# A two-layer graph network on one core: the first eight groups of layer 0 from raw rows of x, one program block up to the end of layer 0, and x loaded from two DMA queues

## The edit

The three phases up to the end of layer 0 become one block, in which each engine runs the parts one after the other and waits on semaphores alone. GpSimd starts with gathering raw rows of x (96 values) for the 4,096 edges of groups 0 to 7, by an index list that is loaded for it; the gathers of T0 begin with group 8, after T0 is stored and the eight raw groups have been asked for. TensorE transposes the raw rows and multiplies them by W and the source attention vectors, ScalarE copies the result to `got_x`, which the first eight groups of layer 0 read in place of the ring. The casts of the source and destination numbers go from GpSimd to VectorE, as does the copy of W transposed from ScalarE. x is loaded in three pieces instead of four (cut at windows 4 and 12 of 25), the middle one from ScalarE's queue, and small loads change places. The accumulator of layer 1 shares its place with the raw rows, so it is cleared by VectorE at the end of layer 0.

```diff
+        for n, (a, b) in enumerate(x_cuts):
+            if n % 2 == 0:
+                load_x(sp, n, a, b)
...
+    def scalar(act):
+        act.dma_start(idx_0[:, :, :], d.src[0:RING * GE].rearrange("(g p j) -> p g j", p=P, j=QUAD)).then_inc(idx_0_in, 16)
...
+        for n, (a, b) in enumerate(x_cuts):
+            if n % 2:
+                load_x(act, n, a, b)
...
+        for g in range(RING + 1):
+            if g < RING:
+                turned(z.NXG + g, GE)
+            if g > 0:
+                act.wait_ge(h_done, z.NXG + g)
+                act.activation(s.got_x[:, g - 1, :, :].rearrange("p j c -> p (j c)"),
+                               ps_h[(z.NXG + g - 1) % PAR][:, 0:QUAD * ACC0], ACT.Copy).then_inc(s.x_kept, 1)
...
+        def turn_raw(g):
+
+            lot = z.NXG + g
+            pe.wait_ge(s.gathered[g], 16 * QUAD)
+            pe.wait_ge(s.xt_copied, lot - PAR + 1)
+            for j in range(QUAD):
+                ins = pe.transpose(ps_x[lot % PAR][0:D, j * P:(j + 1) * P], s.raw_x[:, g, j, :], s.ident[:, :])
+            ins.then_inc(x_turned, 1)
...
-            @block.gpsimd
-            def _(pool):
-                pool.memset(zero_rows[:, :], 0.0).then_inc(zero_set, 1)
-                pool.wait_ge(src_in, 16 * (len(spans) + 1))
-                for k in range(2):
-                    pool.tensor_copy(src_f[:, k, :], src_i[:, k, :]).then_inc(src_made, 1)
...
-                pool.memset(s.acc[1][:, :], 0.0).then_inc(ones_set, 1)
...
+    def gpsimd(pool):
+        pool.memset(zero_rows[:, :], 0.0).then_inc(zero_set, 1)
+        pool.wait_ge(idx_0_in, 16)
+        for g in range(RING):
+            for j in range(QUAD):
+                pool.indirect_dma_start(s.raw_x[:, g, j, :], None, d.x,
+                                        bass.IndirectOffsetOnAxis(ap=idx_0[:, g, j:j + 1], axis=0)).then_inc(s.gathered[g], 16)
...
+    def gpsimd(pool):
+        pool.wait_ge(s.prep, 8)
+        pool.wait_ge(s.idx_copied, 2)
+        pool.wait_ge(s.mx_done, 1)
+        pool.wait_ge(s.t0_stored, 16 * s.t0_parts)
...
+            for g in range(RING, z.G):
+                if g < 2 * RING:
+                    pool.wait_ge(s.x_kept, g - RING + 1)
+                pool.wait_ge(msg_done, base + (g + 1 if g >= 2 * RING else g - RING + 1))
...
+                early = isinstance(it, int) and it == 0
+                rows = s.got_x[:, k, :, :] if early else got[:, k, :, :]
...
+        dve.memset(s.acc[1][0:ACC1, :], 0.0).then_inc(s.ones_set, 1)
```

More of the change, by code:

```diff
@@ L277, in _ @@
                     act.activation(rel_16[:, k, :].rearrange("t (j p) -> t j p", j=QUAD),
-                                   rel_f[:, k, :].rearrange("t (p j) -> t j p", j=QUAD), ACT.Copy).then_inc(rel_16_made, 1)
-                act.wait_ge(rel_16_made, 2)
-                act.dma_start(d.REL.rearrange("(k t) e -> t k e", k=2), rel_16[:, :, :]).then_inc(rel_stored, 16)
-                for k in range(2):
-                    act.wait_ge(rel_turned, k + 1)
-                    act.activation(s.rel[:, k * z.GP:(k + 1) * z.GP, :].rearrange("p g j -> p j g"),
-                                   ps_r[:, 0:QUAD * z.GP].rearrange("p (j g) -> p j g", j=QUAD),
-                                   ACT.Copy).then_inc(rel_copied, 1)
@@ new lines, in scalar @@
+                                   rel_f[:, k, :].rearrange("t (p j) -> t j p", j=QUAD), ACT.Copy).then_inc(s.rel_16_made, 1)
+                act.wait_ge(s.rel_16_made, 2)
+                act.dma_start(d.REL.rearrange("(k t) e -> t k e", k=2), rel_16[:, :, :]).then_inc(s.rel_stored, 16)
+            if g in (RING // 2, RING - 2):
+                k = int(g == RING - 2)
+                act.wait_ge(s.rel_turned, k + 1)
+                act.activation(s.rel[:, k * z.GP:(k + 1) * z.GP, :].rearrange("p g j -> p j g"),
+                               ps_r[:, 0:QUAD * z.GP].rearrange("p (j g) -> p j g", j=QUAD),
+                               ACT.Copy).then_inc(s.rel_copied, 1)
@@ new lines, in tensor, with turn, multiply, lanes @@
+    def tensor(pe):
+        def turn(g):
+            if g >= PAR:
+                pe.wait_ge(s.xt_copied, g - PAR + 1)
+            pe.wait_ge(x_in[x_cut_of(g)], 16 * len(bands(NP)))
+            for j, b in enumerate(blocks_of(g)):
+                ins = pe.transpose(ps_x[g % PAR][0:D, j * NP:(j + 1) * NP], s.x_sb[0:NP, b, :], s.ident[0:NP, 0:NP])
+            ins.then_inc(x_turned, 1)
+        def multiply(g):
+            pe.wait_ge(s.xt_copied, g + 1)
+            if g >= PAR:
+                pe.wait_ge(s.h_copied, g - PAR + 1)
+            for j, b in enumerate(blocks_of(g)):
+                ins = pe.matmul(ps_h[g % PAR][0:NP, j * ROW0:(j + 1) * ROW0], x_t[:, g % PAR, j * NP:(j + 1) * NP],
+                                w_x[:, :], start=True, stop=True)
+            ins.then_inc(h_done, 1)
+        def lanes(out, rows, k, done):
+            for j in range(QUAD):
+                ins = pe.transpose(out[:, j * z.GP:(j + 1) * z.GP],
+                                   rows[:, k, :].rearrange("t (p j) -> t j p", j=QUAD)[:, j, :],
+                                   s.ident[0:z.GP, 0:z.GP])
+            ins.then_inc(done, 1)
+        pe.wait_ge(w_in, 16 * 2)
+        pe.transpose(ps_w[0:D, 0:D], w_raw[:, :], s.ident[0:D, 0:D]).then_inc(w_turned, 1)
+        turn(0)
+        pe.wait_ge(w_copied, 1)
+        pe.wait_ge(att_made, 2)
+        pe.matmul(ps_m[0:D, 0:2 * H0], w_t[:, :], attm[:, :, :].rearrange("p a h -> p (a h)"),
+                  start=True, stop=True).then_inc(comp_done, 1)
+        turn(1)
+        pe.wait_ge(w_x_made, 2)
+        for g in range(z.NXG):
+            if 1 < g + 1 < z.NXG:
+                turn(g + 1)
+            multiply(g)
+            if g == z.NXG // 2 - 1:
+                pe.wait_ge(src_made, 1)
+                lanes(ps_i, src_f, 0, idx_turned)
+                pe.wait_ge(s.idx_copied, 1)
+                pe.wait_ge(src_made, 2)
+                lanes(ps_i, src_f, 1, idx_turned)
+            if g == max(z.NXG - 3, 0):
+                pe.wait_ge(par_in, 16 * 3)
+                pe.transpose(ps_w[0:D, 0:D], pw_raw[:, :], s.ident[0:D, 0:D]).then_inc(w_turned, 1)
+        pe.wait_ge(w_copied, 2)
+        pe.matmul(ps_m[0:1, 0:D], gbias[:, :], s.w_proj[0:D, :], start=True, stop=True).then_inc(comp_done, 1)
+        pe.wait_ge(bias_made, 1)
+        pe.wait_ge(bad_made, 1)
+        pe.matmul(ps_m[:, 0:1], s.ones[0:z.GP, :], bad_1[:, :], start=True, stop=True).then_inc(counted, 1)
+        pe.wait_ge(ext_made, 1)
+        pe.wait_ge(sorted_set, 1)
+        pe.transpose(ps_m[0:2 * H0, 0:NP], ext[:, :], s.ident[0:NP, 0:NP]).then_inc(ext_turned, 1)
+        pe.wait_ge(base_made, 1)
+        for k in range(2):
+            ins = pe.matmul(ps_w[0:1, k * z.GP:(k + 1) * z.GP], base_f[:, k:k + 1], s.ident[0:z.GP, 0:z.GP],
+                            start=True, stop=True)
+        ins.then_inc(base_turned, 1)
+        pe.wait_ge(diag_made, 1)
+        pe.matmul(ps_m[:, 0:2 * H0], s.ones[0:2 * H0, :], ext_diag[:, :], start=True, stop=True).then_inc(s.ext_out, 1)
+        def turn_raw(g):
[4 more added lines that the diff above has]
+                ins = pe.transpose(ps_x[lot % PAR][0:D, j * P:(j + 1) * P], s.raw_x[:, g, j, :], s.ident[:, :])
+            ins.then_inc(x_turned, 1)
+        def multiply_raw(g):
+            lot = z.NXG + g
+            pe.wait_ge(s.xt_copied, lot + 1)
+            if g < PAR:
+                pe.wait_ge(s.h_copied, z.NXG)
+            else:
+                pe.wait_ge(s.x_kept, g - PAR + 1)
+            for j in range(QUAD):
+                ins = pe.matmul(ps_h[lot % PAR][:, j * ACC0:(j + 1) * ACC0], x_t[:, lot % PAR, j * P:(j + 1) * P],
+                                w_x[:, 0:ACC0], start=True, stop=True)
+            ins.then_inc(h_done, 1)
+        turn_raw(0)
+        for g in range(RING):
+            if g == RING // 2:
@@ L355, in _ @@
                 pe.wait_ge(rel_made, 1)
[L356 removed]
+                lanes(ps_r, rel_f, 0, s.rel_turned)
+            if g == RING - 2:
                 pe.wait_ge(rel_made, 2)
[L358 to L373 removed]
@@ new lines, in tensor @@
+                pe.wait_ge(s.rel_copied, 1)
+                lanes(ps_r, rel_f, 1, s.rel_turned)
+            if g + 1 < RING:
+                turn_raw(g + 1)
+            multiply_raw(g)
+    def gpsimd(pool):
+        pool.memset(zero_rows[:, :], 0.0).then_inc(zero_set, 1)
+        pool.wait_ge(idx_0_in, 16)
+        for g in range(RING):
+            for j in range(QUAD):
+                pool.indirect_dma_start(s.raw_x[:, g, j, :], None, d.x,
+                                        bass.IndirectOffsetOnAxis(ap=idx_0[:, g, j:j + 1], axis=0)).then_inc(s.gathered[g], 16)
@@ new lines, in vector, with product @@
+    def vector(dve):
+        dve.memset(s.agg_t[D:D + 1, :], 1.0).then_inc(s.ones_set, 1)
+        dve.memset(s.x1_t[D:D + 1, :], 1.0).then_inc(s.ones_set, 1)
+        dve.memset(s.attr_t[D:D + 1, :, :], 1.0).then_inc(s.ones_set, 1)
```

(215 more changed lines are left out.)

1224 lines of the change are left out of this document (497 added, 727 removed).

## The program it belongs to

```python
# layer 0: graph attention, 4 heads of 24
h = x @ W                                            # a_src, a_dst: h times att_src, att_dst, by head
e = leaky_relu(a_src[src] + a_dst[dst], 0.2)
e = exp(e - segment_max(e, dst)[dst])
out = segment_sum(e / denom[dst] * h[src], dst) + gat_bias
x1 = layernorm(x + ln(x + out @ proj_W.T + proj_b))  # ln has ln_g, ln_b
# layer 1: edge-gated attention, 8 heads of 12
Q, K, V = x1 @ Wq + bq, x1 @ Wk + bk, x1 @ Wv + bv
score = exp(clip(sum(K[src] * Q[dst] / sqrt(12) * E), -5, 5))
y = layernorm(x1 + segment_sum(V[src] * score, dst) / (segment_sum(score, dst) + 1e-6))
```

## Baseline

| | us |
|---|---|
| median of 3 runs | 2182.71 (2179.84 to 2183.72) |
| the profiled execution, its own time | 2181.16 |
| its span in the profile | 2179.3 |
| GpSimd (POOL) busy | 1585.2 (73%) |
| VectorE (DVE) busy | 1406.6 (65%) |
| TensorE (PE) busy | 1476.6 (68%) |
| ScalarE (ACT) busy | 554.4 (25%) |
| 832 gathers of layer 0 (L712), busy | 790.0, with 275.5 idle before them |
| 832 gathers of layer 1 (L1048), busy | 786.9, with 280.7 idle before them |

### Its profile

One profiled execution on the slowest core, in us unless ns is written; L12 is line 12 of the kernel. 1 busy time (PEld: TensorE's weight loads), 2 busy tenths in 40 slices (PEclk: granted clock), 3 DMA queues, 4 the chain that ended last, 5 costly groups with the idle time before them and its releaser, 6 DMA issues. The chain is left out here.

```text
span 2179.3 us, 36372 instructions
## 1 busy us (share of the span) xinstructions
PE 1476.6 (68%) x8119; PEld 1317.4 (60%) x8119; DVE 1406.6 (65%) x4269; ACT 554.4 (25%) x1600; POOL 1585.2 (73%) x1675
## 2 busy tenths in 40 slices
PE   4434444444444444444459999999999999999997
PEld 3433333433333333333348888888888888888886
DVE  4555565655555555555646777777777777777866
ACT  2212232232232222222321222222232232222222
POOL 2777777777777777777737777777777777777775
PEclk8555555555555555555555555555555555555555
DMA  5433333333333333333335556556555555555553
GB/s 128 84 68 78 75 74 80 74 73 79 75 72 81 73 73 80 74 77 76 67 97 150 150 149 152 149 149 152 149 149 150 146 151 150 149 151 150 149 152 81
DMA packets 231212, 241.81 MB, mean 111 GB/s; under 512 B 98233, under 2 KB 203993, under 8 KB 231161
## 3 DMA queue, kind: packets, MB, share of 16 engines
q0 software_dynamic: 66560, 126.20, 25.6%
q1 hardware_dynamic: 153544, 103.21, 18.9%
q10 hardware_dynamic: 11057, 11.87, 1.7%
HBM read 227.15 MB, written 13.96 MB: 111 GB/s over the span
## 5 line engine op out<-in xcount | busy, mean ns | idle before, releaser
L1048 POOL DMA_INDIRECT got<-T,idx x832 | 786.9, 946 | 280.7 <-issue 271.9
L712 POOL DMA_INDIRECT got<-T,idx x832 | 790.0, 949 | 275.5 <-issue 273.1
L827 PE MATMUL ps_acc<-hot,msg 128*100 128x40 f32 x1664 | 323.5, 370 | 569.3 <-DVE msg L928 569.3
L827 PEld LDWEIGHTS ps_acc<-hot,msg 128*100 128x100 f32 x1664 | 292.9, 281 | 588.2 <-DVE msg L928 588.2
L1137 PE MATMUL ps_e<-w_e,attr_t 97*128 97x96 f32 x1664 | 413.8, 430 | 10.4 <-DVE prod_e L1185 9.6
L1137 PEld LDWEIGHTS ps_e<-w_e,attr_t 97*128 97x128 f32 x1664 | 376.0, 331 | 23.1 <-issue 22.4
L1147 PE MATMUL ps_acc<-hot,msg 128*104 128x40 f32 x1664 | 322.4, 369 | 17.1 <-DVE msg L1215 12.2
L1147 PEld LDWEIGHTS ps_acc<-hot,msg 128*104 128x104 f32 x1664 | 308.8, 290 | 37.9 <-DVE msg L1215 37.5
L896 DVE TENSOR_TENSOR sc_a<-got,ps_dst 128x16 f32<-128x16 f32 x208 | 35.6, 171 | 341.3 <-DMA got<-T,idx 301.8
L1181 DVE TENSOR_TENSOR prod<-got,ps_dst 128x384 f32<-128x384 f32 x208 | 115.1, 553 | 210.3 <-DMA got<-T,idx 208.1
L1123 PE MATMUL ps_attr<-cst,attr 128*96 128x128 f32 x832 | 222.4, 423 | 12.6 <-DMA attr<-in_edge_attr_dram 12.6
(11 more groups left out here) (159 smaller groups left out, 1689.6 us busy)
## 6 DMA issues: line engine op xcount, KB each, us to landing
dst_b<-REL SPq DMA_DIRECT2D x416, 120.0 KB
attr<-in_edge_attr_dram SPq DMA_DIRECT2D x208, 192.0 KB
got<-T,idx POOLq DMA_INDIRECT x1664
T<-kv ACTq DMA_DIRECT2D x25, 187.5 KB
win<-QT SPq DMA_DIRECT2D x208, 22.5 KB
QT<-q_t ACTq DMA_DIRECT2D x25, 140.6 KB
win<-DT SPq DMA_DIRECT2D x208, 1.9 KB
out_dram<-y ACTq DMA_DIRECT2D x25, 93.8 KB
```

Source lines behind the costliest of these rows:

```text
L712: pool.indirect_dma_start(got[:, g % RING, j, :], None, d.T0, bass.IndirectOffsetOnAxis(ap=s.idx[:, g, j:j + 1], axis=0)).then_inc(gathere ...
L827: ins = pe.matmul(ps_acc[0:ACC0, 0:WIN], msg[:, n % PAR, j, :], hot[:, n % HOTS, j, :], start=(j == 0), stop=(j == QUAD - 1))
L1048: pool.indirect_dma_start(got[:, g % RING, j, :], None, d.T1, bass.IndirectOffsetOnAxis(ap=s.idx[:, g, j:j + 1], axis=0)).then_inc(gathere ...
```

## Timing with the edit

The edit saved 1.1% of the run time.

The changed kernel takes 2155.28 us (median of 4 runs, 2153.42 to 2163.99) against 2182.19 us before: a ratio of 0.9885, 95% interval 0.9856 to 0.9915. It is faster by 27 us, clear of noise, and 10 us slower than forecast.

What follows compares the result with a forecast made beforehand. GpSimd's gathers, one every 1.25 us, were taken to bound the kernel where the change acts. A gain of 42 us less 3 of stop and 2.5 of clearing, about 37, gave 2145 us, range 2138 to 2153.

Steps and rivals of the forecast that it cites:

- GpSimd's gathers bound the kernel: Layer 0: 832 gathers, one every 1.25 us; VectorE needs only 2.4 us a group against 5.0 us of gathering.
- the gathers taken away were the gain: Behind T0: 32 fewer gathers, 40 us, and a start 2 us earlier end the gathers near 1050 us, gaining 42.
- the gathers keep their pace: Layer 0: 800 gathers at 1.253 us; strongest way to slower, 1.28 us each, about 2194 us; chance of slower 0.02.
- The raw gathers under the first phase: GpSimd, first phase: 32 raw gathers run from about 7 to 47 us, where it had little to do.
- the first gather of T0: GpSimd, layer 0: starts at about 48 us, 2 us earlier, as T0's stores were issued by 39.9 us.
- The clearing of the accumulator: Between the layers: 5.4 us on GpSimd, now follows VectorE's last work of layer 0; some 2 or 3 us show.
- Layer 1 unchanged: Layer 1: has the same 832 gathers and keeps its time.
- The stop of GpSimd on a full ring: Layer 0: ring full by 88 us, message of group 8 at about 93; up to 5 us of stop, 3 summed.
- the first message of layer 0: VectorE, group 0: taken at the old start, 73.5 us, then 2.4 us a group; less stop if the block starts earlier.
- The sum: Whole kernel: 42 less 3 of stop less 2.5 of clearing, about 37 us gained.

## Looking back

### Why the prediction was right in kind and missed its size

The main cause of the gain: the pace of layer 0 is set by GpSimd, which issues one gather every 1.25 us, and 32 of its 832 gathers now run under the first phase, from 4.5 to 45.3 us, where it had little to do. The same joined block (the phases up to the end of layer 0 in one) without the raw rows took 2181.79 us against 2181.61 (ratio 1.0007, interval 0.9996 to 1.0018), so nothing else in the change, the joined phases, the new order of loads, the second queue for x, gains anything on balance. The main cause of the shortfall of 10 us against the forecast: GpSimd stood for 12.6 us on a full ring, the eight buffers that the gathers fill and the messages empty, where the forecast had counted 3.

Point by point:

- That GpSimd's gathers bound the kernel, and that the gathers taken away were the gain: right, by that run.
- That the gathers keep their pace: right. Their median duration was 944 ns before and after, and beside the one stop they came every 1.25 us.
- The raw gathers under the first phase from about 7 to 47 us, and the first gather of T0, the table of products, at about 48: right, nearly. They ran from 4.5 to 45.3 us; T0 followed at 49.0 us in a profile with the usual time, and at 54.5 in one of a longer execution (2156.07 and 2163.99 us; the numbers below come from these two).
- The clearing of the accumulator, now on VectorE between the layers, priced at 2 or 3 us: right. It takes 5.33 us, and the gap between the last gather of layer 0 and the first of layer 1 grew from 27.53 to 30.60 us.
- Layer 1 unchanged: right. From its first gather to the end it took 1058.4 us before, 1057.4 in the profile with the usual time.
- The stop of GpSimd on a full ring, priced at up to 5 us and entered in the sum with 3: this is the step that failed. It measured 12.6 us in the usual profile and 16.6 in the longer one. The step took the first message of layer 0 (the scored rows of a group, for TensorE to sum) at its old time, 73.5 us, or sooner. But the change brings new work that the sum had no term for: the gathered raw rows must be transposed and multiplied by the weights on TensorE and copied by ScalarE twice a group, and in the order of both engines this stands ahead of the work on the nodes' own rows (the edge from each node to itself, which layer 0 adds), without which layer 0 does not begin. ScalarE came to the exponential of the own rows only behind the last raw copy, at 62.1 and 70.8 us in the two profiles, though its input was there at 51.8 and 57.0; the first message came at 81.0 and 90.5.

That this product is the cause was shown by leaving out seven of its eight groups, with all the gathers kept: the kernel took 2144.32 us against 2155.28 and 2156.46, and the stop fell to 4.75 us. The delay grows with the groups that are multiplied. Take as a mark the VectorE copy that closes the first phase's chain: from it to the first message it took 27.7 us with no product, 29.3 with one group, 32.3 with four, and 37.0 and 41.1 with all eight, so the whole product costs 9 to 13 us of delay. The last gather of layer 0 came 11.0 us sooner with one group than with eight in the usual profile; 7.8 of these are the stop, and 2.5 a first gather of T0 that came sooner because the first phase ended sooner, before any raw product and thus not by this edit.

The sum, with the usual profile: the last gather of layer 0 moved from 1092.4 to 1064.4 us, 28 us, where 39 were forecast (42 less 3 of stop). Of the 11 that are missing, the stop has 9.6 and the later start on T0 (49.0 against 48) has 1. From the 28, 3.1 us went to the clearing, and about 1 came from layer 1: the span of the profile is 26 us shorter (2153.3 against 2179.3), and the medians are 27 apart. Against the joined block without raw rows the accounts close: 32 gathers are 40 us, less 12.6 of stop, less 4.0 by which its first gather of T0 came sooner (45.0 against 49.0), make 23.4, and its last gather stood at 1088.4, 24.0 later. Those 4.0 us are the first phase, whose mark stood at 39.9 us there and at 44.0 here; why it ended later with the raw rows is open.

Four groups of raw rows instead of eight show the same limit from the other side: there was no stop, and the kernel took 2161.31 us, only 5 to 6 us more, though 16 gathers, 20 us, went back behind T0. The queue that loads x does not make the stop: with x loaded from SyncE's queue alone the kernel took 2153.66 us, not to be told from the change, and the stop in its profile, of a longer execution, was 16.3 us.

What was not tried: an order in which the own rows go first and the raw products follow between the groups. The banks that TensorE writes the raw products to are shared with the layer's, so it isn't a matter of moving lines; how much of the 12.6 us it would return is open.

### What to carry to other kernels

When work is taken out of the bottleneck's queue by doing part of it another way, price the other way on the engines that now do it, and follow their program order: here the new work was hidden from the bottleneck but stood ahead of its consumer's start. A producer that begins earlier than its consumer gains only as far as the ring between them reaches; the consumer's first result, plus its pace times the groups that it must work off, says where the stop falls. So ask of each group moved ahead when it will be consumed, not only when it is fetched.

### What the runs showed of the hardware

TensorE's pace in the first phase was not the same from execution to execution, and the column of the granted clock did not show it. Four transposes of x took 1.04 us or 0.59 us, a ratio of 1.76, not far from that of the engine's two levels, 1.2 and 2.4 GHz. In the kernel before, the first phase's transposes fell to 0.59 us from 20.49 us on, after 5 us of work without a gap. The changed kernel's TensorE began on x at 7.7 us, waited 5.1 us for x at 12.5, and then, although busy but for one gap of 1.0 us, stayed at 1.04 in the execution of 2163.99 us until 41 us (its timeline):

```profile
40.07 1.04 PE L307 MATMUL bank<-cst,x_sb 125*96 125x125 f32 x4
...
41.95 0.59 PE L307 MATMUL bank<-cst,x_sb 125*96 125x125 f32 x4
...
52.81 1.06 PE L371 MATMUL bank<-cst,acc 128*96 128x128 f32 x4
```

while the windows of the same profile (stretch, its length, TensorE's busy us and instructions, granted clock, DMA share, GB/s) give a granted clock of 1.00:

```profile
25.00:30.00 5.00, 5.00 (x27) 1.00 0.73 200
...
35.00:40.00 5.00, 5.00 (x26) 1.00 0.28 71
```

In all seven traces read here the column is 1.00 from the start of the span until it first falls, whatever the durations. Behind that fall the two agree in this profile: from 50 to 55 us the granted clock is 0.50, and four transposes of raw rows took 1.06 us (L371 above); from 60 to 65 us it is 1.00, and they took 0.60.

In the kernel that multiplies one group of raw rows instead of eight, whose first phase is the same up to the raw product, the transposes fell at 22.26 us (its timeline):

```profile
20.51 1.04 PE L308 MATMUL bank<-cst,x_sb 125*96 125x125 f32 x4
22.26 0.59 PE L308 MATMUL bank<-cst,x_sb 125*96 125x125 f32 x4
```

In a second profile of the changed kernel the change of pace lies between 26 and 28 us. The first phase's chain, up to the VectorE copy that closes it, ended at 41.4, 44.0 and 49.4 us in these three, in the order of that change of pace. Three other kernels with the joined block, without raw rows, with four groups of them, and with x from SyncE's queue, have the same order: the first transposes at 0.59 us came at 20.9, 26.8 and 38.4 us, and the chain ended at 39.9, 43.0 and 45.8. The 5.4 us between the two profiles of the changed kernel are most of the 7.9 us between their times (2156.07 and 2163.99 us); that the pace causes the whole spread wasn't tested, and what decides when it changes stays open. The Trainium skill, on the page "TensorE: Matmul & The Clock Gate", section "Seeing it yourself", warns that the trace's events of this clock gate have been observed to be unreliable on Trainium2; the 1.00 beside 1.04 us agrees with that.
